# Token stage of a language-model tower: where the second layer norm's tokens are written, how the reciprocal deviations are taken, and where the first layer norm's scaling stands

## The diff under test

- VectorE no longer writes `un`. ScalarE does, in four activations per step, one for each sequence, each with that sequence's column of `rstd` as its scale.
- The two powers of a GpSimd step become one, on a tile `var` that holds both variances: that of the first layer norm for group k-2 and that of the second for group k-4. The power stands first in GpSimd's step, then `csq`, then `wsc`.
- VectorE's `hn` for group k-2 goes from the first place in its step to the last.
- On TensorE the products for `dt` go ahead of the transposes of `hn`.
- Two memsets are added at the start.

The core of the diff (declarations and the memsets left out):

```diff
@@ -486,8 +487,24 @@
             inverse(0)
 
             def step(k, slot):
-                w, f, c = k, k - 1, k - 3
-                ws, fs, cs_ = slot, (slot - 1) % 2, (slot - 1) % 2
+                w, b, c, d = k, k - 2, k - 3, k - 4
+                ws, cs_, rs = slot, (slot - 1) % 2, (slot - 1) % 2
+                if live(b) or live(d):
+                    if live(b):
+                        pool.wait_ge(var1_ready, b + 1)
+                        if after(b, 2):
+                            pool.wait_ge(hn_ready, b - 1)
+                    if live(d):
+                        pool.wait_ge(var2_ready, d + 1)
+                        if after(d, 2):
+                            pool.wait_ge(u_ready, d - 1)
+                    pool.tensor_tensor(rstd[:, rs], var[:, rs], mhalf_t[:, :, :], ALU.pow).then_inc(rstd_ready, 1)
+                if live(c):
+                    pool.wait_ge(h1_ready, c + 1)
+                    if after(c, 2):
+                        pool.wait_ge(ssq2_ready, c - 1)
+                    pool.tensor_tensor(csq[:, cs_], h[:, c, :, 1, :], h[:, c, :, 1, :], ALU.mult) \
+                        .then_inc(csq_ready, 1)
                 if live(w):
 
                     if isinstance(w, int):
...
@@ -499,22 +516,6 @@
                                        ALU.mult).then_inc(wsc_ready, 1)
                 if isinstance(k, int) and k < NCH - 1:
                     inverse(k + 1)
-                if live(c):
-                    pool.wait_ge(h1_ready, c + 1)
-                    if after(c, 2):
-                        pool.wait_ge(ssq2_ready, c - 1)
-                    pool.tensor_tensor(csq[:, cs_], h[:, c, :, 1, :], h[:, c, :, 1, :], ALU.mult) \
-                        .then_inc(csq_ready, 1)
-                if live(f):
-                    pool.wait_ge(var1_ready, f + 1)
-                    if after(f, 2):
-                        pool.wait_ge(hn_ready, f - 1)
-                    pool.tensor_tensor(rstd1[:, fs], var1[:, fs], mhalf[:, :], ALU.pow).then_inc(rstd1_ready, 1)
-                if live(c):
-                    pool.wait_ge(var2_ready, c + 1)
-                    if after(c, 2):
-                        pool.wait_ge(u_ready, c - 1)
-                    pool.tensor_tensor(rstd2[:, cs_], var2[:, cs_], mhalf[:, :], ALU.pow).then_inc(rstd2_ready, 1)
                 if at(k, NG):
 
                     pool.wait_ge(bigloaded, 16 * NBIG)
...
@@ -587,8 +588,8 @@
             act.wait_ge(token_loaded, 16 * NTOKEN)
 
             def step(k, slot):
-                f, b, d = k - 1, k - 2, k - 5
-                fs, bs = (slot - 1) % 2, slot
+                f, b, e, d = k - 1, k - 2, k - 4, k - 5
+                fs, bs, es, rs = (slot - 1) % 2, slot, slot, (slot - 1) % 2
                 if live(f):
                     act.wait_ge(h_ps, f + 1)
                     if after(f, 2):
...
@@ -603,6 +604,16 @@
                     uT = bank[5][:, :].rearrange("p (b t) -> p b t", b=GB)
                     act.activation(ut_parts[0:D, bass.ts(d, GB), PAD:PAD + T], uT[0:D], ACT.Copy) \
                        .then_inc(uhi_ready, 1)
+                if live(e):
+                    act.wait_ge(rstd_ready, e + 3)
+                    if at(e, 0):
+                        act.wait_ge(const_rows, 1)
+                    if after(e, 2):
+                        act.wait_ge(uT_ps, e - 1)
+                    for j in range(GB):
+                        ins = act.activation(un[:, es, j, 0:D - 1], h[:, e, j, 1, 0:D - 1], ACT.Copy,
+                                             scale=rstd[:, rs, 1, j:j + 1])
+                    ins.then_inc(u_ready, 1)
                 if live(b):
                     act.wait_ge(hnT_ps, b + 1)
                     if after(b, 2):
...
@@ -799,30 +810,18 @@
                 dve.sem_inc(expert_weights, 1)
 
             def step(k, slot):
-                f, b, c, d, q, e = k - 1, k - 2, k - 3, k - 4, k - 5, k - 6
-                fs, bs, cs_, ds_ = (slot - 1) % 2, slot, (slot - 1) % 2, slot
-                if live(b):
-                    dve.wait_ge(rstd1_ready, b + 1)
-                    if after(b, 2):
-                        dve.wait_ge(hnT_ps, b - 1)
-                    dve.tensor_tensor(hn[:, bs], bank[bs][:, :].rearrange("p (b c) -> p b c", b=GB),
-                                      rstd1[:, bs, :, None].to_broadcast([128, GB, HID]),
-                                      ALU.mult).then_inc(hn_ready, 1)
+                f, b, c, q, e = k - 1, k - 2, k - 3, k - 5, k - 6
+                fs, bs, cs_, vs, rs = (slot - 1) % 2, slot, (slot - 1) % 2, slot, (slot - 1) % 2
                 if live(c):
                     dve.wait_ge(h1_ps, c + 1)
                     dve.tensor_tensor(h[:, c], bank[4][:, :].rearrange("p (b i d) -> p b i d", b=GB, i=2),
                                       b2x[:, None, :, :].to_broadcast([128, GB, 2, D]), ALU.add) \
                        .then_inc(h1_ready, 1)
-                if live(d):
-                    dve.wait_ge(rstd2_ready, d + 1)
-                    if after(d, 2):
-                        dve.wait_ge(uT_ps, d - 1)
-                    dve.tensor_tensor(un[:, ds_, 0:GB, 0:D - 1], h[:, d, :, 1, 0:D - 1],
-                                      rstd2[:, ds_, :, None].to_broadcast([128, GB, D - 1]),
-                                      ALU.mult).then_inc(u_ready, 1)
                 if live(f):
                     dve.wait_ge(ssq1_ready, f + 1)
-                    dve.tensor_scalar(var1[:, fs], ssq1[:, fs], 1.0 / HID, LN_EPS, ALU.mult, ALU.add) \
+                    if at(f, 0):
+                        dve.wait_ge(varset, 1)
+                    dve.tensor_scalar(var[:, vs, 0], ssq1[:, fs], 1.0 / HID, LN_EPS, ALU.mult, ALU.add) \
                        .then_inc(var1_ready, 1)
                 if live(q):
                     uT = bank[5][:, :].rearrange("p (b t) -> p b t", b=GB)
...
@@ -838,8 +837,15 @@
                     dve.wait_ge(csq_ready, c + 1)
                     dve.tensor_reduce(ssq2[:, cs_], csq[:, cs_], AX.X, ALU.add).then_inc(ssq2_ready, 1)
                     dve.wait_ge(ssq2_ready, c + 1)
-                    dve.tensor_scalar(var2[:, cs_], ssq2[:, cs_], 1.0 / D, LN_EPS, ALU.mult, ALU.add) \
+                    dve.tensor_scalar(var[:, vs, 1], ssq2[:, cs_], 1.0 / D, LN_EPS, ALU.mult, ALU.add) \
                        .then_inc(var2_ready, 1)
+                if live(b):
+                    dve.wait_ge(rstd_ready, b + 1)
+                    if after(b, 2):
+                        dve.wait_ge(hnT_ps, b - 1)
+                    dve.tensor_tensor(hn[:, bs], bank[bs][:, :].rearrange("p (b c) -> p b c", b=GB),
+                                      rstd[:, rs, 0, :, None].to_broadcast([128, GB, HID]),
+                                      ALU.mult).then_inc(hn_ready, 1)
                 if isinstance(k, int) and k < NCH - 1:
                     coefficients(k + 1)
                 if at(k, 1):
...
@@ -1109,14 +1115,6 @@
                         ins = pe.transpose(bank[5][:, j * T:(j + 1) * T],
                                            un[:, ds_, j:j + 2, :].rearrange("p b d -> p (b d)"), ident[:, :])
                     ins.then_inc(uT_ps, 1)
-                if live(b):
-
-                    pe.wait_ge(hn_ready, b + 1)
-                    if after(b, 2):
-                        pe.wait_ge(gel_ready, b - 1)
-                    for j in range(GB):
-                        ins = pe.transpose(bank[2 + bs][:, j * T:(j + 1) * T], hn[:, bs, j, :], ident[:, :])
-                    ins.then_inc(hnT_ps, 1)
                 if live(e):
                     if at(e, 0):
                         pe.wait_ge(dt_weights, 1)
...
@@ -1128,6 +1126,14 @@
                             ins = pe.matmul(bank[6][:, j * NH:(j + 1) * NH], ut_parts[:, e * GB + j, PAD:PAD + T],
                                             w_[:, DI:DI + NH], start=(n == 0), stop=(n == 1))
                     ins.then_inc(dt_ps, 1)
+                if live(b):
+
+                    pe.wait_ge(hn_ready, b + 1)
+                    if after(b, 2):
+                        pe.wait_ge(gel_ready, b - 1)
+                    for j in range(GB):
+                        ins = pe.transpose(bank[2 + bs][:, j * T:(j + 1) * T], hn[:, bs, j, :], ident[:, :])
+                    ins.then_inc(hnT_ps, 1)
 
             def running_sums(a):
```

More of the change, by code:

```diff
@@ L149, in build @@
         ssq1 = sb("ssq1", [128, 2, GB])
-        var1 = sb("var1", [128, 2, GB])
-        rstd1 = sb("rstd1", [128, 2, GB])
+        var = sb("var", [128, 2, 2, GB])
+        rstd = sb("rstd", [128, 2, 2, GB])
+        mhalf_t = sb("mhalf_t", [128, 2, GB])
         hn = sb("hn", [128, 2, GB, HID])
@@ L155, in build @@
         ssq2 = sb("ssq2", [128, 2, GB])
-        var2 = sb("var2", [128, 2, GB])
-        rstd2 = sb("rstd2", [128, 2, GB])
         un = sb("un", [128, 2, GB + 1, D])
@@ L219, in build @@
         utset = sem("utset")
+        varset = sem("varset")
```

(7 more changed lines are left out.)

## The program it belongs to

```python
feats = jnp.concatenate([mag_bt, jnp.sin(phase), jnp.cos(phase)], axis=-1)
h = feats @ w1 + b1                                   # 128 hidden columns
mu = jnp.mean(h, axis=-1, keepdims=True)
var = jnp.var(h, axis=-1, keepdims=True)
h = (h - mu) * jax.lax.rsqrt(var + LN_EPS) * gamma + beta
h = jax.nn.gelu(h, approximate=False)
h = h @ w2 + b2                                       # 64 columns
...
h = h + attn_ref(layernorm(h), ...)                   # mixer
h = h + ffn_ref(layernorm(h), ...)                    # 8 experts, top 2
```

## Baseline

| | us |
|---|---|
| median of 3 runs | 630.64 |
| lowest and highest run | 629.23, 632.5 |
| the profiled execution | 632.82 |
| its span in the trace | 630.9 |
| VectorE busy, whole span | 513.3 (81%) |
| TensorE busy, whole span | 542.0 (86%) |
| ScalarE busy, whole span | 319.5 (51%) |
| GpSimd busy, whole span | 299.7 (47%) |
| VectorE busy, 75 to 80 us | 4.90 of 5 |
| ScalarE busy, 75 to 80 us | 3.04 of 5 |
| GpSimd busy, 75 to 80 us | 4.45 of 5 |

### One profiled run, no edit

How to read it: one execution, slowest core, us unless ns; L and a number is a source line. 1 busy time by engine, 2 the same in 40 slices (tenths; PEclk the granted TensorE clock), 3 DMA queues, 4 the chain that set the end, 5 groups by cost and what they waited for, 6 DMA issues and landing times.

```text
span 630.9 us, 12287 instructions
## 1 busy us (share of the span) xinstructions
PE 542.0 (86%) x3426; PEld 298.0 (47%) x3426; DVE 513.3 (81%) x1409; ACT 319.5 (51%) x574; POOL 299.7 (47%) x273
## 2 busy tenths in 40 slices
PE   0387774667999999999999999999999999998987
PEld 0155553446554545454545455464545454543424
DVE  1689998677798889898988888898989898988452
ACT  0345584452746465555455556556464656552322
POOL 3968886035263535363535445362636353635220
PEclk9999997666999999999999999999999999998998
DMA  5501111301224140404040404042332314030221
GB/s 115 116 9 27 33 27 34 117 38 59 61 79 98 47 118 26 132 13 134 8 134 8 134 9 133 25 119 47 101 64 78 99 44 134 8 68 9 69 50 43
DMA packets 37264, 42.11 MB, mean 67 GB/s; under 512 B 25395, under 2 KB 26358, under 8 KB 35062
## 3 DMA queue, kind: packets, MB, share of 16 engines
q1 hardware_dynamic: 30550, 39.96, 23.7%
q10 hardware_dynamic: 6688, 1.83, 1.8%
HBM read 37.20 MB, written 2.49 MB: 63 GB/s over the span
## 4 chain that ended last, share of the span: by engine, by line
PE 51%; DVE 21%; issue 12%; POOL 6%; DMA 4%; ACT 3%; DVEq 1%; SPq 1%; POOLq 0%; ACTq 0%
PE bank L1214 16%; PE bank L1200 12%; PE bank L1323 4%; PE bank L1290 4%; PE bank L1307 3%; DMA share<-share_dram 3%; PE bank L1269 2%; PE bank L1280 2%; DVE dec L936 2%; POOL inv L484 2%; DVE prod L922 2%; PE bank L1170 2%; DVE u2T L965 2%; DVE hid L912 2%; PE bank L1257 2%
## 5 line engine op out<-in xcount | busy, mean ns | idle before, releaser
L643 ACT ACTIVATE hid<-bank,eb 128x512 f32<-128x512 f32 x176 | 115.1, 682 | 97.5 <-PE bank L1200 97.1
L1214 PE MATMUL bank<-hid,ew 128*64 128x512 f32 x512 | 137.4, 619 | 2.0 <-DVE prod L922 1.4
L1200 PE MATMUL bank<-u2T,ew_hi 128*128 128x512 f16 x256 | 98.6, 385 | 6.3 <-DVE hid L912 4.8
L538 POOL TENSOR_TENSOR dec<-dec,dskip_eye 128x512 f32<-128x512 f32 x64 | 80.4, 1269 | 45.9 <-DVE dec L947 45.8
L1200 PE MATMUL bank<-u2T,ew_lo 128*128 128x512 f16 x256 | 97.9, 382 | 0.0
L912 DVE TENSOR_SCALAR hid<-bank,eb 128x512 f32<-128x512 f32 x80 | 59.8, 747 | 35.3 <-PE bank L1200 35.3
L936 DVE SCALAR_TENSOR_TENSOR dec<-csb,cs,mask 128x128 f32<-128x128 f32 x256 | 82.1, 389 | 5.1 <-DVE score L973 4.2
L565 POOL TENSOR_TENSOR yrstd<-yvar,mhalf 128x4 f32<-128x4 f32 x16 | 16.3, 1017 | 130.4 <-DVE yvar L1027 130.4
L947 DVE SCALAR_TENSOR_TENSOR dec<-dec,dt,bank 128x128 f32<-128x128 f32 x256 | 69.8, 340 | 4.9 <-ACT dec L664 3.3
L1200 PEld LDWEIGHTS bank<-u2T,ew_hi 128*128 128x128 f16 x256 | 25.8, 101 | 68.3 <-ACT hid L643 36.9
L1214 PEld LDWEIGHTS bank<-hid,ew 128*64 128x64 f32 x512 | 28.9, 135 | 59.5 <-issue 46.4
(11 more groups left out here) (175 smaller groups left out, 1029.7 us busy)
## 6 DMA issues: line engine op xcount, KB each, us to landing
csb<-cs_dram SPq DMA_DIRECT2D x16, 1024.0 KB, 5.7
share<-share_dram SPq DMA_DIRECT2D x32, 512.0 KB, 5.9
ut_pair<-ut_parts SPq DMA_DIRECT2D x32, 64.0 KB, 2.5
out_tower<-res SPq DMA_DIRECT2D x16, 128.0 KB, 2.0
dec<-in_ew1T ACTq DMA_DIRECT2D x2, 512.0 KB, 9.1
prod<-in_convT SPq DMA_DIRECT2D x1, 768.0 KB, 12.6
ew<-in_ew2T ACTq DMA_DIRECT2D x1, 512.0 KB, 15.1
csb<-in_winT SPq DMA_DIRECT2D x2, 161.0 KB, 7.0
```

Source lines behind the costliest of these rows:

```text
L538: pool.tensor_tensor(dec[:, b], dec[:, b], dskip_eye[:, :, :], ALU.add).then_inc(skip_ready, 1)
L643: act.activation(hid[:, q % 4, :], bank[4 + q % 2][:, :], ACT.Relu, bias=eb1[:, half(q):half(q) + 1]) \
L1200: ins = pe.matmul(bank[4 + q % 2][:, :], w_[:, half(q) * 128:(half(q) + 1) * 128], u2T[:, :], start=(n == 0), stop=(n == 1))
L1214: pe.matmul(down_bank(k, p)[e * D:(e + 1) * D, :], ew2[:, half(q), :], hid[:, q % 4, :], start=(j == 0), stop=(j == 1)).then_inc(down_done, 1)
```

## Measured

New time over old: 1.0684, so slower.

| | before | changed |
|---|---|---|
| median, us | 630.43 (4 runs) | 673.97 (4 runs) |
| lowest and highest, us | 629.23, 632.5 | 672.2, 675.11 |
| span of the profiled execution, us | 630.9 | 673.2 |
| VectorE busy, us | 513.3 | 492.8 |
| ScalarE busy, us | 319.5 | 335.2 |

The changed kernel takes 1.0684 times as long, 95% interval 1.0645 to 1.0723. VectorE has 20 us less to do and the kernel is 43.5 us slower, so the time went into waiting. The row of `h` writes says where: 15 steps took 66.6 us before (4.44 us each) and take 114.6 us now (7.64 us each), 48.0 us more. Everything behind the last `h` is 6.1 us shorter, and the first `h` comes 0.4 us later: 48.0 - 6.1 + 0.4 = 42.3 us, the difference of the spans.

The account below looks back on a forecast made before the run. VectorE set the pace before; after the change it was to wait on a loop through the other engines, 6.0 us against 4.15 us over 15 steps. 630.6 + 28 - 3 (last `un`) gives 656 us, range 646 to 673.

Parts of the forecast that it names:

- the loop that the forecast described: Token stage: `hn` ends VectorE's step, so the next `h` waits for transposes, GELU and output products; 6.0 us per step.
- a short wait: Token-stage loop: VectorE's now exposed wait for ScalarE's half of `ut_parts`, taking the loop from 5.9 to 6.0 us, an estimate.
- The clock in the sum: Token-stage loop: pieces priced at durations read in the kernel before, 3.43 us from `hn` and 2.46 us from `h`.
- another microsecond: Token stage: growth of the loop should TensorE's clock fall with more idle time; it only widens the range upward.
- The length of the old step: Token stage before: one step of 4.15 us between `h` writes, set against the new loop over 15 steps, adding 28 us.
- the early preparation: Early weight preparation on VectorE in the token stage: fits into the new gap and costs nothing extra.
- The end of the stage: Last token-stage step: VectorE loses a 4.27 us `un` beside GpSimd's 4.06 us subtraction, giving back about 3 us.
- Taking 1.08 us of `un` off VectorE: Token-stage step: `un` write leaves VectorE; if overlap hid the loop, step about 3.1 us, kernel near 611 us.

## Afterwards

### Why the prediction missed its range

The forecast was 656 us, 646 to 673, slower; the kernel took 673.97 us. The direction held, and so did the loop that the forecast described; its length was summed up at the wrong clock, and two smaller errors to the other side kept the result within 1 us of the range.

**Main cause, shown.** VectorE's scaling of the first layer norm (`hn`) became the last instruction of its step, while the next step still begins with the add that writes `h` of the same group. Between the two lie TensorE's transposes, ScalarE's GELU with TensorE's first product of another group beside it, and TensorE's output products, and VectorE now waits for them: 57.6 us in all before the 16 `h` writes, against 0.9 us before. A step of the token stage, from one `h` to the next, went from 4.44 to 7.64 us. Moving `hn` alone in the old kernel, with the transposes it needs, gave 681.3 us and a step of 7.67 us, as long as that of the full change. Moving `hn` alone back up behind `h` in the changed kernel gave 637.9 us.

**The loop at full clock: right.** The forecast added the chain from old durations: 3.43 us from `hn` to the end of the output products, 2.46 us from `h` to `hn`, and with a short wait 6.0 us. With TensorE kept busy by extra products its clock was 1.00 for most of the stage, and a step there took 5.86 us, 3.47 and 2.39 us in the two parts; the eight steps between 53.4 and 102.3 us had a mean of 6.11 us.

**The clock in the sum: the step that failed.** The sum priced every TensorE piece of the loop at the durations of the kernel before, where the granted clock was 1.00, and let a lower clock only widen the range by "another microsecond". The step came to 7.64 us in place of 6.0 us, 1.64 us more and over 15 steps 24.6 us. TensorE's idle time per step grew, from 0.38 us before the `hn` transposes in one step before to 3.00 us in one step after, and the granted clock between 50 and 110 us was 0.67 to 0.76, down to 0.50 in stretches in which TensorE was busy with the loop. The output products went from 1.06 to 1.92 us and the first product from 1.12 to as much as 1.92 us, close to what 1.2 GHz in place of 2.4 GHz would give. One step took 7.78 us, 1.92 us more than at full clock, because four TensorE pieces lie one behind the other in it: the transposes of `hn`, the first product, the output products and the transposes of `un`. At full clock the first product and the GELU beside it ended together (95.21 and 95.18 us in one step); at the lower clock the first product ended 0.48 us after a GELU of the same 0.78 us, and set when the output products could start. Six extra products per step, which nobody reads, brought the clock back to 1.00 for most of the stage, the mean step from 7.64 to 6.38 us and the kernel from 674.0 to 656.8 us: the lower clock cost 17.2 us, or a little more, as it was still 0.91 and 0.83 in the first and last stretches. Of the 24.6 us the extra products took back 15 x 1.26 = 18.9 us; the other 5.7 us are steps longer than 6.0 us with the clock kept up. The Trainium skill, page "TensorE: Matmul & The Clock Gate", section "Part 1: The HAM clock gate (the "warmup" mystery)", says that a gate passes half of the 2.4 GHz pulses while the engine has been idle and all of them when it is busy; the two runs agree with it, with 1.92 us against 1.16 us for the same eight products.

**The length of the old step: a little wrong.** The forecast took one step of 4.15 us from the middle of the stage for all 15. Their mean was 4.44 us: they ran from 3.46 to 5.69 us, and the long ones are early steps with weight preparation and late steps with other one-off work. That is 15 x 0.29 = 4.4 us too much predicted loss. That the early preparation costs nothing in the new gap agrees with the trace: in the changed kernel's step from 43.22 to 50.39 us VectorE was still idle 2.72 us behind it, waiting for the output products.

**The end of the stage: right in kind, half in size.** The last `un` was to give back 3 us. The stretch behind the last `h` became 6.1 us shorter. The three kernels with `un` on VectorE, the one before, the one with `hn` alone moved and the one with `un` alone moved back, needed 528.6, 529.0 and 527.2 us there; the three with `un` on ScalarE, the changed one, the one with `hn` back behind `h` and the one with the extra products, needed 522.5, 522.4 and 523.4 us. So 4.7 to 6.5 us belong to that move.

**Luck in the distance.** The last two errors point the same way: the old step made the forecast 4.4 us too slow and the end 3.1 us too slow, while the loop, priced at the wrong clock, made it 24.6 us too fast. 656 + 24.6 - 4.4 - 3.1 + 0.4, the last for the later first `h`, is 673.5 us. With those two terms right the forecast would have been near 649 us, and the measured time far outside a range of the same width.

**Taking 1.08 us of `un` off VectorE: no gain in the steps.** Once VectorE waits for a loop, its own work behind `hn` is free. With `un` put back behind `hn`, the step was 7.67 us against 7.64 us.

So 630.9 + 15 x 3.20 (steps of 7.64 in place of 4.44 us) + 0.4 - 6.1 is 673.2 us, the span. With `hn` back behind `h` the kernel is still 7.2 us slower than the one before, with a mean step of 5.25 us against 4.44 us. The joint power does not hold `hn` there, which starts 0.61 us behind `h` in all 15 steps. Its trace shows a second loop, from `h` through `csq`, `wsc`, the first product and the output products to the next `h`, since the change put `csq`, which needs `h`, ahead of `wsc` on GpSimd; it took 4.49 us in the shortest steps and up to 6.50 us where the products ran slowly. No run changes that order alone, so its share stays open.

### What to carry to other kernels

In a software pipeline, moving an instruction to the end of an engine's step takes away the slack of whatever that engine does first in the next step; before such a move, trace what lies between the two through the other engines and add it up, since the busy shares will not show it. When a change opens gaps on TensorE, price its pieces in the new loop at the lower clock too, and make that the sum rather than the edge of the range. Work shifted to an idle engine pays only where the busy one sets the end: in this kernel at the last step of the stage and nowhere else.

### What the runs showed of the hardware that was not expected

Adding work made a kernel faster: six 128x512 f16 products per step, 1.46 us of TensorE time in its idle gap, took the granted clock between 50 and 110 us from 0.67 to 0.76 up to 1.00 and saved 17.2 us.

VectorE and GpSimd hinder each other on some instructions only. `un` (two inputs in SBUF) took a median of 1108 ns before, about 410 ns where no GpSimd instruction was running when it began, and 4268 ns when it began just behind a GpSimd subtraction of 4.06 us. With `un` put back on VectorE in the changed kernel it began 1.18 us behind that subtraction and took 3.15 us, which is again until the subtraction had ended; `hn`, with one input in a bank of PSUM, took 0.68 to 0.69 us in all six kernels. The Trainium skill, page "SBUF — State Buffer", section "Who interferes with whom", says that a VectorE instruction with two SBUF inputs contends with a GpSimd instruction that reads SBUF, and that the port pair the two share is an exclusive lock; the 4.27 us beside the 4.06 us, and the 3.15 us, agree with it.

The joint power on eight elements per partition took 1.64 us on GpSimd, against 1.01 us for each power on four, so joining two of them saved 0.38 us of GpSimd and not a whole power; either result then comes 0.63 us later than that of a single power would.
